# Order of V, scores and softmax scaling in a fused graph-attention and expert kernel

## The edit

In each graph the scores are computed ahead of V. The exponentials are no longer divided by their sum: PR is EX times the constant 2^14, and V's eviction, both halves, takes 1/sum (times 2^-11) as its scale for each row. The four inverses are one reciprocal and one multiplication of 128x4 in place of four pairs of 128x1. The attention's blocks 0 to 3 follow one another whole, and the next graph's row transposes (two tiles behind block 0, two behind block 1) and mask transposes stand between them; before, the first two tiles and the first mask half stood ahead of the attention. On VectorE, `route` and the next graph's statistics stand behind the softmax, and `place` stands ahead of the first residual addition. On ScalarE, xn_tiles stands behind V's evictions.

```diff
@@ -737,29 +737,36 @@
                     act.wait_ge(exp_bias, 4 * b + j + 1)
                     act.activation(EX[:, j % 2, :], RL[:, j % 2, :], ACT.Exp, scale=k_pos[:, 0:1],
                                    bias=sbias[:, j:j + 1], accum_out=ssum[:, j:j + 1]).then_inc(exp_ready, 1)
-                    act.wait_ge(prob_scale, 4 * b + j + 1)
-                    act.activation(PR[:, 0, j, :], EX[:, j % 2, :], ACT.Copy, scale=srs[:, j:j + 1]).then_inc(prob_high, 1)
-
-                for j in range(JT):
+                    act.wait_ge(exp_ready, 4 * b + j + 1)
+                    act.activation(PR[:, 0, j, :], EX[:, j % 2, :], ACT.Copy, scale=SPROB).then_inc(prob_high, 1)
+
+                def v_high_part(j):
                     act.wait_ge(v_psum, 4 * b + j + 1)
-                    act.activation(VV[:, 0, j, :], ACC[j][:, :], ACT.Copy, scale=TO32).then_inc(v_high, 1)
-                    if j == 1 and routed:
-                        x2_t(b - 1, 2)
-                        x2_t(b - 1, 3)
+                    if j == 0:
+                        act.wait_ge(v_scale, b + 1)
+                    act.activation(VV[:, 0, j, :], ACC[j][:, :], ACT.Copy, scale=srs[:, j:j + 1]).then_inc(v_high, 1)
+
+                relu(0)
+                relu(1)
+                exp_and_high(0)
+                if routed:
+                    x2_t(b - 1, 2)
+                    x2_t(b - 1, 3)
+                relu(2)
+                exp_and_high(1)
+                relu(3)
+                exp_and_high(2)
+                exp_and_high(3)
+                v_high_part(0)
+                v_high_part(1)
+                if routed:
+                    gate(b - 1)
+                v_high_part(2)
+                v_high_part(3)
                 if front:
                     xn_tiles(b + 1, 1 - par)
-                if routed:
-                    gate(b - 1)
-                relu(0)
-                relu(1)
-                for j in range(JT):
-                    exp_and_high(j)
-                    if j + 2 < JT:
-                        relu(j + 2)
-                if front:
                     xt_high(b + 1, 1 - par, [0, 1])
                     mask_t(b + 1, [0])
-                if front:
                     xt_high(b + 1, 1 - par, [2, 3])
                     mask_t(b + 1, [1])
                 else:
@@ -1194,57 +1201,66 @@
                     dve.tensor_scalar(sbias[:, j:j + 1], smax[:, j:j + 1], k_neg[:, 0:1], None,
                                       ALU.mult).then_inc(exp_bias, 1)
 
-                def inverse_sum(j):
-                    dve.wait_ge(exp_ready, 4 * b + j + 1)
-                    dve.reciprocal(srec[:, j:j + 1], ssum[:, j:j + 1]).then_inc(sum_inverse, 1)
-                    dve.wait_ge(sum_inverse, 4 * b + j + 1)
-                    dve.tensor_scalar(srs[:, j:j + 1], srec[:, j:j + 1], SPROB, None, ALU.mult).then_inc(prob_scale, 1)
-
                 def prob_low(j):
                     dve.wait_ge(prob_high, 4 * b + j + 1)
-                    dve.scalar_tensor_tensor(out=PR[:, 1, j, :], in0=EX[:, j % 2, :], scalar=srs[:, j:j + 1],
+                    dve.scalar_tensor_tensor(out=PR[:, 1, j, :], in0=EX[:, j % 2, :], scalar=SPROB,
                                              in1=PR[:, 0, j, :], op0=ALU.mult, op1=ALU.subtract).then_inc(prob_low_ready, 1)
 
-                for j in range(JT):
-                    if j == 2 and not front:
-                        early_table()
+                def inverse_sums():
+                    dve.wait_ge(exp_ready, 4 * (b + 1))
+                    dve.reciprocal(srec[:, :], ssum[:, :]).then_inc(sum_inverse, 1)
+                    dve.wait_ge(sum_inverse, b + 1)
+                    dve.tensor_scalar(srs[:, :], srec[:, :], TO32, None, ALU.mult).then_inc(v_scale, 1)
+
+                def v_low_part(j):
                     dve.wait_ge(v_high, 4 * b + j + 1)
-                    dve.scalar_tensor_tensor(out=VV[:, 1, j, :], in0=ACC[j][:, :], scalar=TO32, in1=VV[:, 0, j, :],
-                                             op0=ALU.mult, op1=ALU.subtract).then_inc(v_low, 1)
-                    if j == 1 and routed:
-                        x2_low(b - 1, 2)
-                        x2_low(b - 1, 3)
-                    if j == 2 and front:
-                        dve.wait_ge(x_loaded[1 - par], 16 * (i + 1 + par))
-                        statistics(b + 1, 1 - par, 0)
+                    dve.scalar_tensor_tensor(out=VV[:, 1, j, :], in0=ACC[j][:, :], scalar=srs[:, j:j + 1],
+                                             in1=VV[:, 0, j, :], op0=ALU.mult, op1=ALU.subtract).then_inc(v_low, 1)
+
+                masked_max(0)
+                masked_max(1)
+                prob_low(0)
+                if routed:
+                    x2_low(b - 1, 2)
+                    x2_low(b - 1, 3)
+                masked_max(2)
+                prob_low(1)
+                masked_max(3)
+                prob_low(2)
+                inverse_sums()
+                prob_low(3)
                 if routed:
                     route(b - 1)
-
-                masked_max(0)
-                masked_max(1)
-                for j in range(JT):
-                    inverse_sum(j)
-                    prob_low(j)
-                    if j + 2 < JT:
-                        masked_max(j + 2)
-
+                v_low_part(0)
+                v_low_part(1)
                 if front:
-                    xt_low(b + 1, 1 - par, [0, 1])
+                    dve.wait_ge(x_loaded[1 - par], 16 * (i + 1 + par))
+                    statistics(b + 1, 1 - par, 0)
                 else:
-                    early_factors()
-                for j in range(JT):
-                    if j == 2 and not front:
-                        rows_low(0, 0)
+                    early_table()
+                v_low_part(2)
+                v_low_part(3)
+
+                def x1(j):
                     dve.wait_ge(attention_psum, 4 * b + j + 1)
                     dve.scalar_tensor_tensor(out=Xt(par, j), in0=ACC[j][:, :], scalar=g_res[:, 0:1], in1=Xt(par, j),
                                              op0=ALU.mult, op1=ALU.add).then_inc(x1_ready, 1)
-                    if j == 1:
-                        if front:
-                            xt_low(b + 1, 1 - par, [2, 3])
-                        if routed:
-                            place(b - 1, 1 - par, i - 1 + par)
-                    if j == 2:
-                        statistics(b, par, 1, range(3))
+
+                if routed:
+                    place(b - 1, 1 - par, i - 1 + par)
+                if not front:
+                    early_factors()
+                x1(0)
+                if front:
+                    xt_low(b + 1, 1 - par, [0, 1])
+                x1(1)
+                if front:
+                    xt_low(b + 1, 1 - par, [2, 3])
+                else:
+                    rows_low(0, 0)
+                x1(2)
+                statistics(b, par, 1, range(3))
+                x1(3)
                 statistics(b, par, 1, [3])
 
             graph(0, 0)
@@ -1489,9 +1505,10 @@
                     for t in (0, 1):
                         x2_t(b - 1, 1 - par, t, b)
                 for j in range(JT):
-                    pe.wait_ge(t_low_ready, 4 * b + j + 1)
                     product(ACC[j][:, :], lambda a, k: XA[a][:, k, j * P:(j + 1) * P],
-                            lambda c, k: WV[:, c, k, :], KT).then_inc(v_psum, 1)
+                            lambda c, k: TT[:, c, k, :], KT,
+                            lambda k: pe.wait_ge(t_low_ready, 4 * b + k + 1) if j == 0 else None
+                            ).then_inc(scores_psum, 1)
                     if j == 1 and routed:
                         for t in (0, 1):
                             logits(b - 1, t)
@@ -1502,31 +1519,27 @@
                             logits(b - 1, t)
 
                 for j in range(JT):
-                    pe.wait_ge(v_low, 4 * b + j + 1)
+                    pe.wait_ge(relu_ready, 4 * b + j + 1)
                     product(ACC[j][:, :], lambda a, k: XA[a][:, k, j * P:(j + 1) * P],
-                            lambda c, k: TT[:, c, k, :], KT).then_inc(scores_psum, 1)
-                    if j == 2 and routed:
-                        positions(b - 1)
+                            lambda c, k: WV[:, c, k, :], KT).then_inc(v_psum, 1)
+                if routed:
+                    positions(b - 1)
+
+                def attend(j):
+                    for k in range(JT):
+                        if j == 0:
+                            pe.wait_ge(prob_low_ready, 4 * b + k + 1)
+                            pe.wait_ge(v_low, 4 * b + k + 1)
+                        for n, (a, c) in enumerate(((0, 0), (0, 1), (1, 0))):
+                            mm = pe.matmul(ACC[j][:, :], PR[:, a, k, j * P:(j + 1) * P], VV[:, c, k, :],
+                                           start=(k == 0 and n == 0), stop=(k == JT - 1 and n == 2))
```

(27 more changed lines are left out.)

## What the kernel has to compute

```python
def gnn(feature, graph, weight, wq, wk):      # feature = layernorm(x), 16 graphs of 512 x 512
    output = feature @ weight                  # "V"
    q, k = feature @ wq, feature @ wk
    alpha = einsum('bno,bmo->bnm', q, k)
    alpha = maximum(alpha, 0.0) * (graph != 0)
    alpha = softmax(alpha, axis=1)             # over n, the output rows
    return einsum('bnm,bmo->bno', alpha, output)

x = x + gnn(layernorm(x), adj, weight, wq, wk)
x = x + ffn(layernorm(x), Wg, W1, W2)          # 8 experts, top 2, each row by its two experts
```

## Baseline

| | |
|---|---|
| time, median of 3 | 1363.76 us (1361.01 to 1365.64) |
| profiled execution: its time, its span | 1364.23 us, 1362.5 us |
| TensorE busy (whole span) | 1220.6 us, 90% |
| VectorE busy | 787.6 us, 58% |
| ScalarE busy | 542.1 us, 40% |
| GpSimd busy | 467.3 us, 34% |
| 50 to 830 us: TensorE busy, granted clock | 738.22 of 780 us, 1.00 |
| 830 to 1362 us: TensorE busy, granted clock | 444.22 of 532 us, 0.94 |

### One profiled run, no edit

How to read it: one execution, slowest core, us unless ns; L and a number is a source line. 1 busy time by engine, 2 the same in 40 slices (tenths; PEclk the granted TensorE clock), 3 DMA queues, 4 the chain that set the end, 5 groups by cost and what they waited for, 6 DMA issues and landing times. The chain is left out here.

```text
span 1362.5 us, 25368 instructions
## 1 busy us (share of the span) xinstructions
PE 1220.6 (90%) x7814; PEld 711.1 (52%) x7815; DVE 787.6 (58%) x2173; ACT 542.1 (40%) x926; POOL 467.3 (34%) x519
## 2 busy tenths in 40 slices
PE   6999999999999999999999998889899889979980
PEld 4444544444444454454454455666666666656650
DVE  5567676667677676676676666663444444444340
ACT  4345444444434534535534533333333333333320
POOL 1010430431331332242242233554444444434453
PEclk9999999999999999999999999899999999999995
DMA  6111431431341440441341232786777777767765
GB/s 232 47 62 47 172 116 73 157 137 67 140 151 51 140 169 33 140 171 34 137 171 55 87 127 92 228 202 133 141 154 158 151 150 156 151 124 154 158 95 76
DMA packets 64629, 171.79 MB, mean 126 GB/s; under 512 B 7232, under 2 KB 11328, under 8 KB 58432
## 3 DMA queue, kind: packets, MB, share of 16 engines
q0 software_dynamic: 30464, 72.43, 23.9%
q1 hardware_dynamic: 34112, 98.66, 22.1%
HBM read 81.87 MB, written 89.19 MB: 126 GB/s over the span
## 5 line engine op out<-in xcount | busy, mean ns | idle before, releaser
L1520 PE MATMUL ACC<-VV,PR 128*128 128x512 f16 x768 | 181.3, 379 | 41.8 <-DVE PR L1205 41.8
L535 POOL TENSOR_SCALAR ve<-mv 128x4 f32<-128x4 f32 x32 | 6.2, 194 | 561.2 <-DVE mv L842 561.2
L1352 PE MATMUL ACC<-XN,W1H 128*128 128x256 f16 (+1 forms) x1280 | 194.1, 265 | 1.0 <-DVE XN L989 1.0
L1352 PE MATMUL ACC<-XN,W1L 128*128 128x256 f16 (+1 forms) x640 | 160.0, 264 | 0.0
L1352 PE MATMUL ACC<-XTH,WM 128*128 128x512 f16 x512 | 155.9, 381 | 2.8 <-DVE WM L983 2.8
L595 POOL DMA_INDIRECT out_dram<-XTL,token x54 | 84.3, 1560 | 206.6 <-DMA out_dram<-XTL,token 99.0
L1352 PE MATMUL ACC<-WV,XTH 128*128 128x512 f16 x512 | 152.3, 379 | 0.0
L1352 PE MATMUL ACC<-TT,XTH 128*128 128x512 f16 x512 | 152.2, 379 | 0.0
L565 POOL DMA_INDIRECT sorted_x<-X2S,slot x128 | 136.9, 1070 | 42.1 <-issue 36.6
L1520 PEld LDWEIGHTS ACC<-VV,PR 128*128 128x128 f16 x768 | 70.2, 97 | 133.3 <-issue 32.7
L1352 PEld LDWEIGHTS ACC<-XN,W1H 128*128 x1280 | 121.6, 101 | 14.8 <-issue 1.3
(11 more groups left out here) (237 smaller groups left out, 2228.8 us busy)
## 6 DMA issues: line engine op xcount, KB each, us to landing
XBUF<-sorted_x SPq DMA_DIRECT2D x56, 528.0 KB, 6.5
XBUF<-in_x_dram SPq DMA_DIRECT2D x16, 1024.0 KB, 5.8
ADJ<-in_adj_dram SPq DMA_DIRECT2D x16, 1024.0 KB, 7.3
out_dram<-XBUF SPq DMA_DIRECT2D x16, 1024.0 KB, 3.9
wraw<-in_L_ffn_W_dram SPq DMA_DIRECT2D x16, 512.0 KB, 4.3
XBUF<-sorted_x SPq DMA_DIRECT2D x24, 264.0 KB
sorted_x<-X2S,slot POOLq DMA_INDIRECT x128
PR<-in_L_gnn_wq_dram SPq DMA_DIRECT2D x1, 1024.0 KB, 5.7
```

Of the source, the lines that this page charges most:

```text
L535: pool.tensor_scalar(ve[:, q, :], mv[:, q, :, 1], 1.0, EPS, ALU.mult, ALU.add).then_inc(s_ln, 1)
L1352: last = pe.matmul(bank, left(a, k), right(c, k), start=(k == 0 and n == 0), stop=(k == terms - 1 and n == 2))
L1520: mm = pe.matmul(ACC[j][:, :], PR[:, a, k, j * P:(j + 1) * P], VV[:, c, k, :], start=(k == 0 and n == 0), stop=(k == JT - 1 and n == 2))
```

## Expected

TensorE was taken to bound the attention half; 41.8 us of probability waits removed against 27 us of new XN waits gave about 15 us gained, 1348 us, range 1332 to 1362.

## Measured

Faster: a run takes 2.6% less time than it did.

The changed kernel takes 1329.03 us, the median of 4 runs (1328.61 to 1330.23), against 1364.7 us (1361.01 to 1368.16, 4 runs) for the kernel before: a ratio of 0.974, interval 0.9713 to 0.9768. That is 35.7 us less, outside the predicted range on the fast side.

The account below looks back on a forecast made before the run.

Parts of the forecast that it names:

- All 41.8 us go: In the attention, TensorE's 48 waits for the low half of the probabilities, 41.8 us, should vanish under V's matmuls.
- The next graph's XN comes late: TensorE's transposes behind attention block 0 wait about 1.8 us for XN in each of 15 graphs, 27 us more.
- statistics to nb: Preparing the next graph's XN, from the start of the statistics to the end of nb, takes 5.3 us.
- block 0 of the attention: On TensorE, attention block 0 lasts 2.6 us and is followed by the transposes of XN.
- the second tile: Two XN tiles take another 1.5 us, so the second is ready about 4.8 us after the attention starts.
- the statistics were to start 2 us ahead of the attention: On VectorE, routing and low halves of V blocks 0 and 1, ahead of the statistics, end 2 us before the attention.
- the softmax chain: Max, exp, inverse, high and low half over four blocks; to end about 6 us before the first attention matmul.
- the routing and the two low halves of V behind it: VectorE's work ahead of the next graph's statistics: routing, 2.3 us, then the low halves of V blocks 0 and 1.
- The sum: Over the kernel, 41.8 us less and 27 us more, about 15 us gained: 1348 us.
- The slower side: VectorE's queue delays statistics another 2.5 us; TensorE idles 4.3 us a graph, about 1385 us; chance of slower 0.10.

## Looking back

### Why the prediction missed

**The main cause of the gain.** The softmax's inverse stood inside a chain that is serial over four blocks: exponential, sum, inverse, high half, low half. ScalarE sat idle for the inverse 34.6 us in all ahead of its 64 evictions of the probabilities; after the change it is idle 2.0 us there (before, then after; busy us, mean ns, idle us ahead of them):

```profile
L741 ACT ACTIVATE PR<-EX,srs 128x512 f16<-128x512 f32 x64 | 46.2, 722 | 34.6 <-DVE srs L1201 34.6
```

```profile
L741 ACT ACTIVATE PR<-EX 128x512 f16<-128x512 f32 x64 | 40.3, 629 | 2.0
```

Most of TensorE's 41.8 us of waiting for the probabilities came from there: with the old order kept and only the division left out, 5.6 us of them remained and the graph part (the time to the first transpose of the expert part) was 36.9 us shorter, while the whole change made it 34.3 us shorter. The new order with the inverse kept in each block brought only 8.6 us in the graph part (1361.8 to 1351.9 us in the medians): the wait for the probabilities went too, but 32.0 us of waits for V's low halves and for the next graph's XN took its place. So either half of the change takes away most of the wait for the probabilities; they differ in what comes back. V behind the scores is what lets 1/sum be known when V is evicted, and the shorter chain makes the gain. The inverse kept, with the statistics moved further ahead, was not run, so it is open how much of the gain such an order alone could reach.

**All 41.8 us go: right, and sized too small.** The prediction read the wait for the probabilities off the list of waits and removed it whole. It did go whole, but a wait costs more than its row in the list. In the changed kernel with only the next graph's statistics moved ahead of the routing on VectorE (1311.7 us), TensorE has the same number of matmuls and waits for nothing from 50 us to the end of the graph part, so that kernel is the measure of both waits. From the end of the last wait of the start-up to the end of the graph part it took 743.3 us (35.41 to 778.7), the changed kernel 757.6 us (36.25 to 793.8) and the kernel before 792.8 us (35.30 to 828.1). These are the first matmuls behind the start-up, in the same order:

```profile
35.41 0.59 PE L1368 MATMUL ACC<-XTH,WM 128*128 128x512 f16 x1 [2.80 <-DVE WM L990]
```

```profile
36.25 0.46 PE L1368 MATMUL ACC<-XTH,WM 128*128 128x512 f16 x1 [2.80 <-DVE WM L990]
```

```profile
35.30 0.58 PE L1352 MATMUL ACC<-XTH,WM 128*128 128x512 f16 x1 [2.80 <-DVE WM L983]
```

So the waits removed were worth 49.5 us, not 41.8. An estimate from the rows gives nearly the same: twelve attention matmuls take 2.75 us and the last of them 0.38, so each starts 0.215 us after the one before, and a matmul ahead of a wait costs its full 0.38 us; 48 times the 0.165 us between them is 7.9 us, which makes 49.7 us.

**The next graph's XN comes late: the mechanism right, the size wrong. This is the step that failed.** The prediction had TensorE wait 1.8 us in each of 15 graphs, 27 us in all. The list shows 0.65 us in the graph looked at and 8.7 us over 14 graphs; in time the waits cost 14.3 us (757.6 less 743.3), about half of the forecast. Of its links, statistics to nb (GpSimd's last step ahead of XN) was 5.3 us as forecast (5.33), block 0 of the attention 2.6 us, and the second tile 1.5 us behind nb. Only one was off: the statistics were to start 2 us ahead of the attention, and started 3.0 us ahead. About half of that 1 us is the softmax chain, which ended 6.5 us ahead of the attention (494.24 and 500.70 us) instead of 6; the other half is the routing and the two low halves of V behind it, which took 3.45 us where 4 were allowed. The link had no row behind it, but was an estimate of where two engines' queues would stand after a dozen rearranged steps, and a wait that is a small difference of long queues takes the whole error: 1 us of 1.8.

That I had counted ScalarE's steps end to end as their rows last may be why the chain ended sooner than forecast; it was only argued. Two things in the trace shorten that queue. A row begins before the one ahead of it has ended (an eviction from 487.42 for 0.60 us, the exponential at 487.91). And a probability eviction with the constant as its scale takes 629 ns, with a scale for each row 722 ns. The Trainium skill, page "ScalarE: Activation LUTs", section "What ACT_TABLE_LOAD costs", has both: some 93 ns for each operand that is a pointer, as a scale for each row is, and some 93 ns of overlap between neighbours. The trace agrees with the first (93 ns on the probabilities, 85 ns on V's eviction, 597 to 682 ns) and about with the second (0.11 us in the pair above).

**The sum.** It set 41.8 us against 27 us, 15 us of gain. Measured, it is 49.5 against 14.3 us, 35.2 us; the start-up took 0.9 us longer, which leaves the 34.3 us of the graph part, and the expert part gave 1.2 us. The larger error is the wait for XN, 12.7 us, the smaller the removed wait, 7.7 us; both pointed the same way, and either alone would have left the time inside the predicted range.

**The slower side.** The prediction's way to a slower kernel was statistics that start another 2.5 us later. The wait does follow their start. Where they start 6.5, 3.0 and 1.2 us ahead of the attention (statistics ahead of the routing, the changed kernel, the changed kernel with the inverse in each block), TensorE waits 0, 0.65 and 2.27 us in the graph looked at, the last for V's low halves and XN together; at 1.2 us the kernel is still 0.7% faster than before.

### What to carry to other kernels

Ask of a scalar that stands between two steps of a serial chain whether it can be applied to the other factor of the product, or to a later eviction: what it is worth is the chain's delay in each block, not the operation's own time. After a reordering, find the queue that moved back (here the statistics of the next graph) and look at what waits for it; here one more move of three lines was worth another 17 us. A forecast wait that is the difference of long queues needs a range as wide as the error of those queues.

### What the runs showed that was not expected

- TensorE's clock. With the transposes put ahead of the attention the engine sat idle for 3.25 us in a graph, and the granted clock in the next 2.60 us was 0.50 (1.2 GHz); before the idle time it was 1.00. The half clock cost about 1.27 us in that graph on top of the wait, and more in the next, where the clock stayed at 0.50 for 5.6 us. In the changed kernel, behind 0.65 us of idleness, it was 1.00. The Trainium skill, page "TensorE: Matmul & The Clock Gate", section "What's actually happening", gives the same two levels, 1.2 GHz for an idle engine and 2.4 GHz for a busy one, and the windows agree.
- A wait costs TensorE more than the list of waits shows. Removing 8.7 us of listed waits was worth 14.3 us, and the 41.8 us of listed waits of the kernel before 49.5 us.
